# Mix-weight norms through memory and a POOL product, in a recurrent kernel with two feed-forward stages

## The diff under test

The inverse norms are stored to a DRAM tensor and loaded back by one load that repeats all 2048 of them on each of the 128 partitions. POOL makes the mix weights of all eight rows, one row in each of blocks 1 to 8 of the recurrence, after that block's statistics, into a buffer for eight rows. The diagonal matrices, the norm matmuls, and VectorE's part of the mix weights go.

```diff
-        cwb = sb("cwb", [P, 2, K2, D])
-        cwn = sb("cwn", [P, 2, K2, D])
+        cwn = sb("cwn", [P, B, K2, D])
...
-        cinv_diag = sb("cinv_diag", [P, B, K2, P])
+        cinv_row = sb("cinv_row", [P, D * B])
...
@@ block.sync, after the loads of the MLP weights, before load_x(0, 0)
+            sp.wait_ge(cn_pow, 1)
+            sp.dma_start(norms.rearrange("(k p b) -> p k b", k=K2, p=P),
+                         cinv[:, :].rearrange("p (k b) -> p k b", k=K2)).then_inc(cinv_st, 16)
+            sp.wait_ge(cinv_st, 16)
+            sp.dma_start(cinv_row[:, :],
+                         norms.rearrange("(a n) -> a n", a=1).broadcast_to([P, D * B])).then_inc(cinv_ld, 16)
...
@@ block.gpsimd
+            def mix_weights(bt):
+                for k in range(K2):
+                    pool.tensor_scalar(cwn[:, bt, k, :], cw[:, k, :], y_feat[:, k, bt:bt + 1], None, ALU.mult)
+                pool.drain()
+                inv = cinv_row[:, :].rearrange("p (o b) -> p o b", b=B)[:, :, bt]
+                for k in range(K2):
+                    l = pool.tensor_tensor(cwn[:, bt, k, :], cwn[:, bt, k, :], inv, ALU.mult)
+                l.then_inc(cwn_ok, 1)
             for n in range(NBLK - 1):
                 stats(n, 0, D)
                 stats(n, 1, H)
+                if n == 1:
+                    pool.wait_ge(cinv_ld, 16)
+                if 1 <= n <= B:
+                    mix_weights(n - 1)
...
@@ block.tensor
-            def norms(bt, ks=range(K2)):
-                for k in ks:
-                    l = mm(norm_bank(bt)[:, k * P:(k + 1) * P], ones32[:, :], cinv_diag[:, bt, k, :], start=(k == 0))
-                if k == K2 - 1:
-                    l.then_inc(nps[bt % 2], 1)
-            LAST_NORMS = {1: (0, 0), 3: (0, 1), 4: (1, 0), 5: (1, 1)}
...
-                    if last_block:
-                        if slot in LAST_NORMS:
-                            bt, k = LAST_NORMS[slot]
-                            norms(bt, (k,))
-                    elif slot in X_SLOTS:
+                    if slot in X_SLOTS and not last_block:
...
-                    pe.wait_ge(cwn_ok[a], pr + 1)
-                    if bt == 0:
-                        pe.wait_ge(cwn_ok[1], 1)
+                    pe.wait_ge(cwn_ok, bt + 1)
...
-                if blk == 2 and bt + 2 < B:
-                    norms(bt + 2)
...
@@ block.vector
-            def mix_diagonal(bt):
-                if bt == 0:
-                    dve.wait_ge(cn_pow, 1)
-                for k in range(K2):
-                    l = dve.tensor_scalar(cinv_diag[:, bt, k, :], ident32[:, :], cinv[:, k * B + bt:k * B + bt + 1],
-                                          None, ALU.mult)
...
-            DIAGONAL = [(21, 0), (22, 0), (27, 0), (28, 0), (28, 1), (30, 1), (31, 0), (31, 1)]
...
-            FIRST_MIX = [(0, 1), (2, 0), (2, 1), (5, 0), (5, 1), (11, 0), (11, 1), (12, 0)]
-            def first_mix(slot, pos):
...
-            def mix_weights(bt):
-                a = bt % 2
-                for k in range(K2):
-                    l = dve.tensor_scalar(cwb[:, a, k, :], cw[:, k, :], y_feat[:, k, bt:bt + 1], None, ALU.mult)
-                link(l)
-                dve.wait_ge(nps[a], bt // 2 + 1)
-                for k in range(K2):
-                    l = dve.tensor_tensor(cwn[:, a, k, :], cwb[:, a, k, :], norm_bank(bt)[:, 0:D], ALU.mult)
-                l.then_inc(cwn_ok[a], 1)
...
-                    if blk == 2:
-                        next_mix(2 * pr + 2)
```

## What the kernel has to compute

```python
x = x + ffn0(recurrence(x, y))                       # 8 x 512 x 256
scale = 1.0 / math.sqrt(in_f)                        # in_f = 256
w = scale * weight[:, :, :, 0] * y[:, None, :]       # b, out 256, in 256
dnorm = jax.lax.rsqrt(jnp.sum(w * w, axis=2, keepdims=True) + 1e-08)
w = w * dnorm                                        # one norm for each batch row and output column
E = Efou.reshape(b, in_f, img_size)
x1 = jnp.einsum('boi,bil->bol', w, E)
x = x + ffn1(x1)                                     # three blocks: linear, layernorm, gelu, linear, residual
```

## Where the time went without the edit

| what | value |
|---|---|
| time, median of 3 runs | 1554.76 us (1554.74 to 1558.12) |
| the profiled execution's own time | 1557.92 us |
| its span | 1556.1 us |
| busy PE / PEld / VectorE (DVE) / ScalarE (ACT) / POOL | 92 / 74 / 57 / 47 / 15% |
| granted TensorE clock | 0.999 |
| chain that ended last: PE / ACT / DVE / issue | 63 / 17 / 13 / 6% |

### One profiled run, no edit

How to read it: one execution, slowest core, us unless ns; L and a number is a source line. 1 busy time by engine, 2 the same in 40 slices (tenths; PEclk the granted TensorE clock), 3 DMA queues, 4 the chain that set the end, 5 groups by cost and what they waited for, 6 DMA issues and landing times.

```text
span 1556.1 us, 57012 instructions
## 1 busy us (share of the span) xinstructions
PE 1424.4 (92%) x23051; PEld 1144.9 (74%) x23051; DVE 882.0 (57%) x5023; ACT 729.0 (47%) x3388; POOL 238.2 (15%) x634
## 2 busy tenths in 40 slices
PE   7888999999999999999999999999999987999998
PEld 7667777777777777777777777777777765667675
DVE  5666666666666666666666666666666663222222
ACT  2134555555545554555455555555555453443433
POOL 2301111111111111111111111111111111111111
PEclk9999999999999999999999999999999999999999
DMA  5110000000000000000000000000000011011000
GB/s 163 42 36 13 13 13 13 13 13 13 13 13 13 13 12 13 13 13 13 13 13 13 13 12 13 13 13 13 13 13 13 10 36 34 14 41 55 0 28 28
DMA packets 33086, 33.04 MB, mean 21 GB/s; under 512 B 3249, under 2 KB 30389, under 8 KB 32822
## 3 DMA queue, kind: packets, MB, share of 16 engines
q1 hardware_dynamic: 32822, 29.40, 6.0%
HBM read 20.97 MB, written 8.39 MB: 19 GB/s over the span
## 4 chain that ended last, share of the span: by engine, by line
PE 63%; ACT 17%; DVE 13%; issue 6%; POOL 0%; DMA 0%; POOLq 0%; SPq 0%; ACTq 0%; DVEq 0%
PE bank L456 59%; DVE rh_hi L1265 6%; ACT tr L986 4%; DVE h L1285 2%; ACT u_t L943 2%; ACT half_ring L996 2%; ACT cand_keep L994 2%; PE bank L531 2%; PE bank L878 2%; DVE h L1287 1%; ACT hp_hi L999 1%; ACT q2T L952 1%; DVE yo L1243 1%; ACT hp_half L1002 1%; ACT u_t L948 1%
## 5 line engine op out<-in xcount | busy, mean ns | idle before, releaser
L456 PEld LDWEIGHTS bank<-h,wpart 128*128 128x128 f16 x7104 | 262.0, 105 | 111.8 <-DVE h L1285 109.1
L456 PE MATMUL bank<-h,wpart 128*128 128x8 f16 x7104 | 326.2, 169 | 7.9 <-DVE h L1285 6.4
L456 PE MATMUL bank<-x_blk,wx 128*128 128x128 f32 (+2 forms) x792 | 276.8, 458 | 7.7 <-DMA wx<-in_Wh 7.7
L456 PE MATMUL bank<-rh_hi,wpart 128*128 128x8 f16 x4064 | 190.5, 170 | 96.7 <-DVE rh_hi L1265 96.7
L456 PEld LDWEIGHTS bank<-rh_hi,wpart 128*128 128x128 f16 x4064 | 147.5, 105 | 146.7 <-DVE rh_hi L1265 142.2
L456 PE MATMUL bank<-h_lo,wpart 128*128 128x8 f16 x3552 | 231.3, 171 | 0.4 <-DVE h_lo L1290 0.4
L456 PEld LDWEIGHTS bank<-x_blk,wx 128*128 128x128 f32 x792 | 199.3, 315 | 14.2 <-DMA wx<-in_Wh 7.7
L996 ACT ACTIVATE half_ring<-h 128x16 f32<-128x16 f32 x512 | 110.7, 216 | 210.8 <-DVE h L1287 210.8
L994 ACT ACTIVATE cand_keep<-bank 128x16 f32<-128x16 f32 x512 | 94.7, 185 | 233.3 <-PE bank L456 233.1
L1285 DVE TENSOR_TENSOR_SCAN h<-zero_z,cand_keep 128x32 f16<-128x32 f32 x512 | 116.2, 227 | 128.0 <-ACT cand_keep L994 112.5
L456 PEld LDWEIGHTS bank<-h_lo,wpart 128*128 128x128 f16 x3552 | 164.7, 106 | 4.4 <-DVE h_lo L1290 0.5
(11 more groups left out here) (181 smaller groups left out, 2338.0 us busy)
## 6 DMA issues: line engine op xcount, KB each, us to landing
x_blk<-in_xT SPq DMA_DIRECT2D x32, 128.0 KB, 2.3
xt<-in_xrows SPq DMA_DIRECT2D x32, 128.0 KB, 2.1
mixed<-xo SPq DMA_DIRECT2D x32, 128.0 KB, 1.7
out<-result SPq DMA_DIRECT2D x8, 512.0 KB, 3.0
x<-mixed SPq DMA_DIRECT2D x12, 256.0 KB, 3.9
hm<-in_qT SPq DMA_DIRECT2D x6, 256.0 KB
hm<-in_scT SPq DMA_DIRECT2D x12, 128.0 KB
x<-in_w1T SPq DMA_DIRECT2D x1, 1024.0 KB, 8.0
```

Of the source, the lines that this page charges most:

```text
L456: return pe.matmul(o, l, r, start=start, stop=True, skip_group_check=True)
```

## Timing with the edit

New time over old: 1.0062, so slower.

The changed kernel takes 1565.3 us (median of 4 runs, 1562.83 to 1567.9) beside 1555.55 us of the kernel before in the same comparison: a ratio of 1.0062, with a 95% interval from 1.0047 to 1.0077. It is slower by about 10 us. The profiled execution took 1567.9 us, with a span of 1566.1, against a span of 1556.1 before.

What follows compares the result with a forecast made beforehand. TensorE was taken to bound the MLP stage, and a chain through TensorE, ScalarE and VectorE each recurrence step. Savings of 2.7 + 0.9, less 1.5 for the load, made about 2 us less: 1552.6 us, range 1548.5 to 1557.5.

Steps and rivals of the forecast that it cites:

- POOL's products are hidden: Recurrence: 32 POOL products, 0.25 to 1 us each, cost nothing because POOL idles over 10 us between its statistics.
- The strongest way to the other side: Recurrence: POOL products slow VectorE's short chain operations, about 6 us more with a full load wait, 1561 us; slower 0.12.
- The repeated load of the norms: Sync queue, ahead of the third input block: a 1 MB load makes it wait 0 to 4 us once, taken as 1.5.
- The diagonal matrices that VectorE no longer builds: Recurrence: sixteen builds leave VectorE, only two pairs on the chain of waits, 0.47 and 0.48 us, saving 0.9 us.
- The norm matmuls of six rows in the MLP stage: Closing MLP stage, bound by TensorE: removing six batches' norm broadcast, 0.45 us each, saves 2.7 us.

Runs made afterwards that it cites:

- POOL's second product 0.13 us shorter for each operation: Changed kernel with the second product reading 256 norms side by side instead of every eighth of 2048: 1564.55 us, 1.0044 of before.
- four others with the same loads: Changed kernel with six rows' products in the MLP stage (1558.96 us), first product alone (1557.81), norms side by side (1564.55), or products on VectorE (1556.37).

## Afterwards

### Why the prediction was wrong

Forecast was about 2 us less, and the change made the kernel 0.62% slower (1565.3 us beside 1555.55). **The main cause is that POOL's products hold up VectorE's scans in the recurrence: 1.3 us in each of eight blocks, 10.5 us in all, of which the second product makes 1.1 us a block.** A scan is the VectorE operation that makes the new state h of a step; it is made twice, in f16 and in f32, and both inputs lie in SBUF. The timeline of the changed kernel at one row's two products, each two POOL operations shown as one line (start us, us, engine, line, operation):

```profile
166.28 1.88 POOL L441 TENSOR_SCALAR cwn<-cw,y_feat 128x256 f32<-128x256 f32 x2
166.33 0.20 DVE L1270 TENSOR_TENSOR_SCAN h<-zero_z,cand_keep 128x32 f32<-128x32 f32 x1
166.57 0.22 DVE L1273 TENSOR_TENSOR h_lo<-h 128x16 f16<-128x16 f32 x1
167.38 0.35 DVE L1250 SCALAR_TENSOR_TENSOR rh_hi<-tr,half_ring 128x16 f16<-128x16 f32 x1 [0.58 <-ACT tr L983]
...
168.31 1.66 POOL L445 TENSOR_TENSOR cwn<-cwn,cinv_row 128x256 f32<-128x256 f32 x2
168.60 0.64 DVE L1268 TENSOR_TENSOR_SCAN h<-zero_z,cand_keep 128x32 f16<-128x32 f32 x1 [0.21 <-ACT cand_keep L991]
169.16 0.89 DVE L1270 TENSOR_TENSOR_SCAN h<-zero_z,cand_keep 128x32 f32<-128x32 f32 x1
169.29 0.43 PE L472 MATMUL bank<-h,wpart 128*128 128x8 f16 x10 [0.32 <-DVE h L1268]
170.08 0.17 DVE L1273 TENSOR_TENSOR h_lo<-h 128x16 f16<-128x16 f32 x1
...
170.31 0.27 PE L472 MATMUL bank<-h_lo,wpart 128*128 128x8 f16 x4 [0.59 <-DVE h_lo L1273]
```

The same scans take 0.23 and 0.20 us in an ordinary step. The first one, started 0.29 us into POOL's product, ends at 169.24, about when the first of POOL's two operations does (168.31 + 0.83 = 169.14, if the two are equally long); the second ends at 170.05, when the other does (169.97). They are not slowed in proportion: each ends within 0.1 us of the end of a POOL operation, as it would if it waited for it. Both are on the chain: TensorE's next gates wait for the first, and h_lo for the second. The two waits, 0.41 and 0.69 us, with 0.17 of rh_hi under the first product, make 1.27 us, which is the block's loss.

Seven of the eight blocks show the same lengths to 0.01 us. In the fourth the product starts with the first scan, and the second scan and h_lo, a subtraction of 0.17 us with both inputs in SBUF, are held instead; h_lo ends at 289.41, POOL at 289.38:

```profile
287.67 1.71 POOL L445 TENSOR_TENSOR cwn<-cwn,cinv_row 128x256 f32<-128x256 f32 x2
...
287.81 0.84 DVE L1270 TENSOR_TENSOR_SCAN h<-zero_z,cand_keep 128x32 f32<-128x32 f32 x1
...
288.69 0.72 DVE L1273 TENSOR_TENSOR h_lo<-h 128x16 f16<-128x16 f32 x1
```

So it is not a matter of scans alone. With POOL's second product 0.13 us shorter for each operation, the scans were 0.13 us shorter too, and a block 0.23 us.

Point by point:

- That POOL's products are hidden, because POOL idles for over 10 us between its statistics, is the step that failed. POOL did have the time, and its operations' length (0.95 and 0.85 us) lay inside the estimate of 0.25 to 1 us. But idle time of the engine that takes work over says nothing about what its operations do to the other engine. With the products of six rows moved to the MLP stage the six blocks went back to 38.3 us, and the kernel took 1558.96 us beside 1557.22 of before; with the first product alone it took 1557.81 us, and with the products on VectorE in its idle slots 1556.37 us.
- The strongest way to the other side was named rightly, POOL slowing VectorE's short operations, but priced at about 6 us beside a full wait for the load, and slower as a whole was given a chance of 0.12. It cost 10.5 us. POOL's work was put at 2 us a block and is 3.6, but its length is not what counts: the first product, 1.88 of the 3.6 us, costs 0.2 us a block.
- The repeated load of the norms, sent ahead of the third input block, was expected to cost 0 to 4 us, taken as 1.5: TensorE waited 1.78 us in the changed kernel, and 0.3 to 1.8 in four others with the same loads, so that 1.5 came near is partly luck.
- The diagonal matrices that VectorE no longer builds were to give back 0.9 us, as two pairs of the builds stood on the chain of waits. The block that held them was 42.32 us before; without its wait for the load it is 41.97 to 42.01 us in all five kernels without the builds, so they gave 0.3. A piece's time on the chain is here three times what its removal gives.
- The norm matmuls of six rows in the MLP stage were to give 2.7 us. That the passes are gone and nothing stands in their place was as forecast, and the size was about right too, though the stage from the late part of the first mix to its end went only from 253.7 to 252.0 us. The difference lies at its start. From there to the third bias matmul (mpart) it is 5.43 us before and 6.41 in the changed kernel, 1.0 more; behind that it is 248.3 and 245.6 us, 2.7 less, and in the four other kernels without these matmuls it is 1.9 to 3.0 less. TensorE had idled for 3.15 us ahead of the stage, and its granted clock was then at the lower of its two levels (0.50 of 2.4 GHz) for over 4 us in this execution, against over 2 us before. That start is 5.3 to 6.3 us in the four others, so the 1.0 us does not come from the change.

Both starts in steps of 2 us, before and then after (stretch, length, busy time of PE, PEld, DVE, ACT, POOL, granted clock as a share of 2.4 GHz, DMA, GB/s), each with the third bias matmul from the timeline:

```profile
1302.41:1304.41 2.00, 2.00 (x5) 1.63 (x6) 0.00 (x0) 0.00 (x0) 0.00 (x0) 0.50 0.22 70
1304.41:1306.41 2.00, 2.00 (x8) 1.37 (x7) 0.00 (x0) 0.91 (x2) 0.00 (x0) 0.64 0.03 10
...
1307.84 0.27 PE L456 MATMUL bank<-mpart,ones_bf 128*128 128x256 bf16 x1
```

```profile
1314.09:1316.09 2.00, 2.00 (x5) 1.63 (x6) 0.00 (x0) 0.00 (x0) 0.00 (x0) 0.50 0.26 74
1316.09:1318.09 2.00, 2.00 (x7) 1.44 (x6) 0.00 (x0) 0.81 (x2) 0.00 (x0) 0.50 0.03 4
1318.09:1320.09 2.00, 2.00 (x8) 1.45 (x8) 0.00 (x0) 0.39 (x1) 0.00 (x0) 0.65 0.02 8
...
1320.50 0.27 PE L472 MATMUL bank<-mpart,ones_bf 128*128 128x256 bf16 x1
```

The account of the profiled executions: 0.2 at the start, 1.5 in the block of the load, 10.5 in the eight blocks, -0.4 in the rest of the recurrence and -1.7 in the MLP stage make 10.1; the spans differ by 10.0.

The Trainium skill, page "SBUF — State Buffer", section "Who interferes with whom", says that a VectorE instruction with two SBUF inputs contends with a GpSimd instruction that reads SBUF (GpSimd is POOL). It also says that the pair of ports they share is an exclusive lock, and that issue order decides who is blocked. The trace agrees for POOL's product of two 128 x 256 tensors, whose operations the scans and h_lo outlast by 0.03 to 0.13 us. It agrees only in part for the product of a tensor with one number for each partition, which reads SBUF too: a scan just after its start took its ordinary 0.20 us, while rh_hi in seven blocks and rh_lo in one are held until 1.44 to 1.46 us after the start of its two operations, which end after 1.88 (POOL's spans in a trace are rough); with that product alone a block lost 0.2 us. And it does not agree for the short operations of POOL's row statistics: rh_lo, with both inputs in SBUF, started 0.16 us into one of 0.58 us and took its ordinary 0.17. For which part of its time a POOL operation holds VectorE was not tried. Nor does any run show what happens to a VectorE operation that reads one input from PSUM beside such a product of two tensors, since none met one.

### What to carry to other kernels

Before work is moved to an idle POOL, look at which VectorE operations will run beside it, not only at POOL's own idle time: if they take two inputs from SBUF and stand on a serial chain, each may wait for the end of a POOL operation that is several times longer than itself. Put such work where VectorE idles; the same products that cost 1.3 us a row in the recurrence cost next to nothing in gaps of VectorE in the MLP stage, or in VectorE's own idle slots. In a single load queue in program order, a large load that is not urgent delays the small urgent ones behind it: here a 1 MB load took the next input block from 2.8 to 6.1 us.

### What the runs showed of the hardware

- POOL's product of two 128 x 256 tensors stretched scans of 0.23 and 0.20 us on VectorE to 0.64 and 0.89; shortened from 0.850 to 0.722 us, it stretched them to 0.51 and 0.76. In one block it stretched a subtraction from 0.17 to 0.72.
- POOL's product of a 128 x 256 tensor with one number for each partition takes 0.95 us, and that of 128 x 2048 in the first iteration, which adds a constant too, 1.97, for eight times the elements: small operations on POOL are not cheap in proportion.
- Reading one operand with a step of 32 bytes made POOL's product 18% longer (0.850 against 0.722 us). The Trainium skill, page "GPSIMD Engine Reference", section "7. Performance pitfalls for Q7 kernels", gives about 50% more cycles for each element read with a step over 8 bytes; here only one of two operands had it, and the measured 18% is for the whole operation.
